# A new order of the vector engine's work, and gathered slots and slot lists kept for two passes by turns, in an attention-pooling recommender kernel

## The chip, the cores and the metric

The kernel runs on one core of one Trainium2 chip. The metric is the device time of one execution in microseconds (us), median of several runs. The engines are named as the profile names them: PE is TensorE, DVE is VectorE, ACT is ScalarE, POOL is GpSimd, SP is SyncE, which here only starts DMAs.

## The reference

For each of 2048 users there is a history of 200 (tag, artist) pairs. The embeddings (64 wide, tables of 12500 rows) are looked up, a small network scores each entry of the history against the user's query, a masked softmax over the history weighs the keys, and a second network gives one probability for the user. Cut to what matters:

```
user_emb = user_table[user_id];  q = tag_table[target_tag]
keys = tag_table[hist_tags] + artist_table[hist_artists]            # 200 x 64 a user
att_in = concat([q, keys, q - keys, q * keys])
h = prelu(att_in @ att_w0 + b0);  h = prelu(h @ att_w1 + b1)        # 80, then 40 wide
score = where(t < seq_length, h @ att_w2 + b2, -1e9)
hist_att = softmax(score) @ keys
z = prelu MLP over concat([user_emb, q, artist_emb, hist_att])      # 256 -> 128 -> 64 -> 1
y = sigmoid(z)
```

## The kernel before

Many ids lie outside the tables and are clipped to the last row, so most entries of a history are the same key. The kernel counts the equal ones and walks only the others. Users are sorted by how many others they have and cut into 16 **groups** of 128, one user a partition. A group is walked in **passes** of 8 slots: one slot is one gathered row for each of the 128 users. A group has as many passes as its longest user needs, at least 2: 15 in group 0, falling to 2 in groups 14 and 15, together 120. A pass has two halves, k = 0 and k = 1, of 4 slots each; nearly every tile exists once for each half.

What a half k of pass i goes through:

- **SP** copies the slot list of the half to `stage[k]` (L443). **POOL** gathers 4 slots by that list into `got[k]` (L561), one indirect DMA a slot. It waits for the list (`s_stage`) and until the slots of the pass before have been used (`s_summed`). The first pass of a group uses other tiles (`first_stage`, `first_got`) and gathers fewer slots.
- **ACT** `lift` copies a flag for each pair of slots and the first slot of each pair into `keys[k]` (L648, L649), after it has waited for the gathers.
- **DVE** `fill` adds the second slots (L1182, two instructions) and multiplies by the query (L1188). This frees `got[k]` and makes `keys[k]`.
- **PE** `turn` transposes the four tiles (L802), ACT copies them out (`turn`, L638; before that `base` L624 sets the sum's start and `hold` L633 keeps the keys for the weighted sum).
- PE `layer0` (L808), ACT `relu0` (L661), DVE `prelu0` (L1200, the 81x512 form), PE `layer1` (L815), ACT `relu1` (L665), DVE `prelu1` (L1200, the 128x256 form), PE `layer2` (L825).

Once a pass: DVE `scores` (L1216, L1219) masks the 8 scores and takes the least with the one carried from before; ACT `exp` (L669, L671); DVE `weigh` (L1225 multiplies one column by the number of copies, L1230 multiplies the held keys by the weights) and `add_up` (L1237, the sum over the slots and the sum so far). DVE `extract` (L1164 to L1173) finds the next 8 slots of every user of the **next** group: a search for the 8 largest codes, a cast, a replacement and a mask. Group 0 has no group before it, and extracts for itself as well.

Once a group, in its first two passes: DVE sets the next group up, `setup_ids` (L1102 to L1123) and `setup_slots` (L1133 to L1153); the second network of the group two before (`mlp_...`) and the user's query run on all engines; ACT and DVE each load a few numbers of the next group into registers (`look_ahead`: four loads on ACT, two on DVE).

All orders are written out by hand, each engine runs its own list, and semaphores join them. PE's order in the loop is turn(0, i), layer1(1, i-1), layer0(0, i), layer2(1, i-1), turn(1, i), layer1(0, i), layer0(1, i), layer2(0, i). ACT's is lift(0, i), relu0(1, i-1), base, hold and turn of half 0, relu1(1, i-1), lift(1, i), relu0(0, i), base, hold, exp(i-1) and turn of half 1, relu1(0, i). DVE's loop before is this:

```
fill_next(0, g, i)
prelu0(1, i - 1)
extract(g + 1, i - first, 1)
prelu1(1, i - 1)
fill_next(1, g, i)
prelu0(0, i)
scores(i - 1, g, r, i - 1 - first)
weigh(i - 1, g, i - 1 - first)
prelu1(0, i)
add_up(i - 1)
```

## Time and profile before

| | before |
|---|---|
| median of 3 runs | 1552.6 us (1548.59 to 1557.15) |
| profiled execution, its own time | 1550.34 us |
| its span, first to last instruction | 1548.5 us |
| granted TensorE clock, mean over the span | 0.607 of full speed |
| start-up until the first `fill` | about 122 us |

A row of the timeline has the start and the duration in us, the engine, the line of the code, the operation, the tiles written and read, how many instructions are merged, and in brackets how long the engine stood idle before, and for what. Idle "for issue" means that the engine waited for nothing that the profile shows: its instruction list was held up by register work, branches or waits long fulfilled. Waits and register work themselves have no rows; they show as such gaps. PE's rows are modelled.

### The profile page before, as it was taken

The numbers are of one execution on the slowest core, as the hardware profiler recorded it, in microseconds if no ns is written. First come the engines' busy times: TensorE is split into PE (matmuls) and PEld (weight loads), VectorE is DVE, ScalarE is ACT, GpSimd is POOL, SyncE is SP. The second block draws the span as 40 slices with busy tenths as digits, with TensorE's granted clock in tenths as the row PEclk, the third lists the DMA queues.
The fourth block names the chain that finished last, engine by engine and source line by source line (L and its number), as shares of the span: only waits on it lengthen the run. The fifth ranks groups of instructions, "written<-read, shape, count | busy, mean of one in ns | idle before, by whom it ended". The sixth has DMA issues, their size and how long they took to land. (4 is left out here: it accounts for less than half of the span.)

```text
span 1548.5 us, 22824 instructions
## 1 busy us (share of the span) xinstructions
PE 1124.1 (73%) x3593; PEld 569.1 (37%) x3594; DVE 1091.9 (71%) x3135; ACT 770.3 (50%) x2086; POOL 918.4 (59%) x967
## 2 busy tenths in 40 slices
PE   0014888869969878868877969879686969677655
PEld 0002343334434434434444434434343434334332
DVE  3816778677777777768767777677777777767765
ACT  2402555545545555554555545545454545455442
POOL 7733776657757746756766647657474647455510
PEclk9999555555565565565555565555556565666675
DMA  7881111411211111111111101112021102011110
GB/s 274 220 308 20 26 25 24 32 18 27 29 25 25 28 24 22 25 29 22 26 30 22 33 15 26 30 19 34 15 35 18 31 15 36 15 28 30 27 16 3
DMA packets 83747, 66.16 MB, mean 43 GB/s; under 512 B 60118, under 2 KB 66902, under 8 KB 82966
## 3 DMA queue, kind: packets, MB, share of 16 engines
q0 software_dynamic: 31232, 35.52, 13.0%
q1 hardware_dynamic: 51730, 24.05, 6.1%
q10 hardware_dynamic: 772, 6.47, 1.0%
q14 instruction: 11, 0.09, 0.0%
q8 instruction: 2, 0.03, 0.0%
HBM read 53.82 MB, written 18.04 MB: 46 GB/s over the span
## 5 line engine op out<-in xcount | busy, mean ns | idle before, releaser
L561 POOL DMA_INDIRECT got<-bank,stage x832 | 796.3, 957 | 518.4 <-issue 248.1
L808 PE MATMUL p<-keys_t,w_keys 128*81 128x512 f32 x480 | 454.8, 1049 | 44.8 <-ACT keys_t L638 44.5
L802 PE MATMUL p_t<-ident,keys 128*128 128x128 f32 x960 | 250.4, 412 | 157.7 <-DVE keys L1188 157.7
L825 PEld LDWEIGHTS p_s<-w,hid 128*128 128x128 f32 x960 | 224.5, 299 | 285.0 <-issue 285.0
L815 PE MATMUL p_1s<-hid,w 81*64 81x256 f32 x960 | 255.3, 622 | 6.3 <-DVE hid L1200 6.3
L661 ACT ACTIVATE neg<-p 81x512 f32<-81x512 f32 x240 | 141.6, 590 | 218.4 <-PE p L808 217.8
L802 PEld LDWEIGHTS p_t<-ident,keys 128*128 128x128 f32 x960 | 179.3, 223 | 170.1 <-DVE keys L1188 169.9
L1200 DVE SCALAR_TENSOR_TENSOR hid<-neg,coslopes,p 81x512 f32<-81x512 f32 x240 | 177.4, 739 | 59.1 <-ACT neg L661 58.6
L825 PE MATMUL p_s<-w,hid 128*128 128x2 f32 x960 | 194.2, 307 | 26.1 <-DVE hid L1200 25.0
L638 ACT ACTIVATE keys_t<-p_t 128x512 f32<-128x512 f32 x240 | 141.0, 588 | 90.1 <-PE p_t L802 90.1
L1200 DVE SCALAR_TENSOR_TENSOR hid<-neg,coslopes,p_1s 128x256 f32<-128x256 f32 x240 | 114.3, 476 | 95.0 <-ACT neg L665 95.0
L808 PEld LDWEIGHTS p<-keys_t,w_keys 128*81 128x81 f32 x480 | 80.3, 226 | 216.9 <-issue 216.9
L633 ACT ACTIVATE held<-keys 128x256 f32 x240 | 98.9, 412 | 116.5 <-DVE keys L1188 110.8
L1182 DVE SCALAR_TENSOR_TENSOR keys<-got,pair 128x64 f32<-128x64 f32 x416 | 98.6, 278 | 70.0 <-ACT keys L649 69.5
L1237 DVE TENSOR_REDUCE held<-part 128x585 f32 x120 | 142.1, 1184 | 0.0
L624 ACT ACTIVATE p<-c_q 81x512 f32 (+1 forms) x240 | 141.2, 588 | 0.0
L1188 DVE TENSOR_TENSOR keys<-keys,query 128x256 f32<-128x256 f32 x240 | 102.3, 426 | 32.9 <-DVE keys L1182 2.8
L665 ACT ACTIVATE neg<-p_1s 128x256 f32<-128x256 f32 x240 | 91.6, 382 | 60.3 <-PE p_1s L815 60.2
L1230 DVE TENSOR_TENSOR part<-held,prob 128x585 f32<-128x585 f32 x120 | 92.5, 771 | 37.5 <-DVE prob L1225 37.5
L648 ACT ACTIVATE pair<-slot_pair 128x2 f32 x240 | 48.1, 200 | 127.2 <-issue 78.0
L815 PEld LDWEIGHTS p_1s<-hid,w 81*64 81x64 f32 x960 | 70.4, 195 | 79.1 <-issue 44.8
L1164 DVE MAX8 top<-codes 128x8 f32<-128x400 f32 x137 | 77.9, 568 | 1.1 <-issue 0.4
(169 smaller groups left out, 850.7 us busy)
## 6 DMA issues: line engine op xcount, KB each, us to landing
got<-bank,stage POOLq DMA_INDIRECT x832, 2.4
bank<-main SPq DMA_DIRECT2D x2, 3104.0 KB
group_row<-sorted_rows SPq DMA_DIRECT2D x17, 204.0 KB
stage<-slot_rows SPq DMA_DIRECT2D x208, 2.0 KB
row_sb<-hist SPq DMA_DIRECT2D x4, 800.0 KB, 27.7
bank<-tag_table SPq DMA_DIRECT2D x1, 3125.0 KB
bank<-artist_table SPq DMA_DIRECT2D x1, 3125.0 KB
main<-tag_table ACTq DMA_DIRECT2D x1, 3104.0 KB
```

The source lines that it names most:

```text
L561: pool.indirect_dma_start(out=tile[k][:, t, :], out_offset=None, in_=bank, in_offset=bass.IndirectOffsetOnAxis(ap=by[k][:, t:t + 1].bitcas ...
L624: act.activation(p_0[k][0:X0, :].rearrange("x (t b) -> x t b", b=P), c_q[:, bass.ds(g % 2, 1), :].broadcast_to([X0, CHUNK, P]), ACT.Copy)
L633: act.activation(held[:, bass.ds((i % 2) * (PASS + 1) + k * CHUNK, CHUNK), 0:E], keys[k][:, :, E:P], ACT.Copy) \
L638: act.activation(keys_t[k][:, :], p_t[k][:, :], ACT.Copy).then_inc(s_keys_t[k], 1)
L661: act.activation(neg_0[k][:, :], p_0[k][0:X0, :], ACT.Relu, scale=-1.0).then_inc(s_neg0[k], 1)
L802: mm = pe.transpose(p_t[k][:, t * P:(t + 1) * P], keys[k][:, t, :], ident[:, :])
L808: pe.matmul(p_0[k][0:X0, :], w_keys[:, :], keys_t[k][:, :], start=False, stop=True, skip_group_check=True).then_inc(s_l0[k], 1)
L815: mm = pe.matmul(p_1[k][s * HALF_P:(s + 1) * HALF_P, :], w_1[:, :], by_parity[:, s], start=True, stop=True)
L825: mm = pe.matmul(p_s[:, c:c + 2], hid_1[k][:, t * P // 2:(t + 2) * P // 2], w_2[:, :], start=True, stop=True)
L1188: dve.tensor_tensor(keys[k][:, :, 0:E], keys[k][:, :, E:P], asked.broadcast_to([P, CHUNK, E]), ALU.mult) \
L1200: dve.scalar_tensor_tensor(hid, neg, coslope, x, ALU.mult, ALU.add).then_inc(done, 1)
L1237: dve.tensor_reduce(so_far, part[:, :, :].rearrange("p t e -> p e t"), AX_X, ALU.add).then_inc(s_sum, 1)
```

## The change

DVE's loop now works on the weighted sum of the pass before last. The sum `weigh` and `add_up` of pass i-2 stand around prelu0(1, i-1); `extract` is cut in two, the search behind fill(1), the rest behind `scores`:

```
fill_next(0, g, first, i)
weigh(i - 2, g)
prelu0(1, i - 1)
add_up(i - 2)
prelu1(1, i - 1)
fill_next(1, g, first, i)
extract_top(g + 1, 1)
prelu0(0, i)
scores(i - 1, g, r, i - 1 - first)
extract_rows(g + 1, i - first, 1)
prelu1(0, i)
```

The multiplication by the number of copies (`times`) is done in the first pass of a group alone. `setup_ids` is cut in five and spread over the first two passes, and the `weigh` and `add_up` of the two last passes of a group move into the first two of the next. DVE's `look_ahead` stands behind prelu1(1) where it stood ahead of it. ACT's `exp` stands behind `turn` of half 1. `hold` waits for `weigh` of two passes before where it waited for `add_up`.

`got` and `stage` are doubled: passes of a group after the first use parity q = 0 and 1 by turns. SP and POOL have the two parities written out, in loops over two passes with a branch for an odd one; ACT and DVE compute q from the pass number and address `got` with it, and ACT counts the landed gathers of both parities.

```diff
-        got = [sb(f"got{k}", [P, CHUNK, E]) for k in range(SLOTS)]
+        stage = [[sb(f"stage{q}{k}", [P, CHUNK], I32) for k in range(SLOTS)] for q in range(2)]
+        got = [sb(f"got{k}", [P, 2, CHUNK, E]) for k in range(SLOTS)]
...
+            def next_pass(q):
+                pool.reg_add(loads[q], loads[q], 16)
+                for k in range(SLOTS):
+                    pool.wait_ge(s_planned, 1)
+                    pool.wait_ge(s_stage[q][k], loads[q])
+                    pool.wait_ge(s_summed[k], turn)
+                    for t in range(CHUNK):
+                        gather(got[k][:, q, t, :], stage[q][k], t, s_got[q][k])
...
-                with pool.Fori(first + 1, end):
-                    pool.reg_add(turn, turn, 1)
...
+                pool.reg_add(turn, turn, 1)
+                next_pass(0)
+                with pool.If(others > 1):
+                    with pool.Fori(0, others // 2):
+                        next_pass(1)
+                        pool.reg_add(turn, turn, 1)
+                        next_pass(0)
+                        pool.reg_add(turn, turn, 1)
...
-                    act.wait_ge(s_sum, i)
+                    act.wait_ge(s_part, i)
...
             def lift_next(k, g, r, first, i):
+                q = (i - first - 1) % 2
                 if k == 0:
-                    act.reg_add(landed, landed, LANDED)
-                lift(k, i, got[k], [(s_got[k], landed)], g, r, i - first)
+                    for n in range(2):
+                        act.reg_add(landed[n], landed[n], lands[n])
+                    act.reg_mov(lands_next, lands[0])
+                    act.reg_mov(lands[0], lands[1])
+                    act.reg_mov(lands[1], lands_next)
+                lift(k, i, got[k][:, bass.ds(q, 1), 0::2, :].rearrange("p a t e -> p (a t) e"),
+                     [(s_got[n][k], landed[n]) for n in range(2)], g, r, i - first)
...
-                    step(1, i, g, i - 1)
+                    step(1, i, g)
+                    exp(i - 1)
...
-            def fill_next(k, g, i):
+            def fill_next(k, g, first, i):
+                q = (i - first - 1) % 2
                 if k == 0:
                     dve.reg_add(summed, summed, 1)
-                fill(k, got[k], s_summed[k], summed, g, i)
+                fill(k, lambda t: got[k][:, bass.ds(q, 1), t, :].rearrange("p a e -> p (a e)"), s_summed[k], summed, g, i)
...
                 fill_first(0, g, first)
                 if before:
+                    weigh(older_pass, g - 1)
                     prelu0(1, first - 1)
-                look_ahead(g)
+                    add_up(older_pass)
+                setup_signs(g + 1)
                 if before:
                     prelu1(1, first - 1)
+                look_ahead(g)
                 fill_first(1, g, first)
+                setup_some(g + 1)
                 prelu0(0, first)
...
                     scores(first - 1, g - 1, r_ago, n_ago)
+                setup_ids(g + 1)
...
                 fresh(g, first, before)
-                setup_ids(g + 1)
+                setup_stamps(g + 1)
                 prelu1(1, first)
-                fill_next(1, g, second)
+                fill_next(1, g, first, second)
+                setup_codes(g + 1)
                 prelu0(0, second)
```

DVE, from the head of its loop; the names are the tiles, `ISA` rows are register work. Before:

```order
L1180 REGISTER_ALU [waits s_planned]
L1182 SCALAR_TENSOR_TENSOR keys<-got,pair 128x64 [waits s_lifted0]
L1182 SCALAR_TENSOR_TENSOR keys<-got,pair 128x64
L1188 TENSOR_TENSOR keys<-keys,query 128x4x64 [waits s_summed0,s_query,s_planned]
L1200 SCALAR_TENSOR_TENSOR hid<-neg,coslopes,p 81x512 [waits s_neg01]
L1164 MAX top<-codes 128x8 [waits s_slots,s_slots_0,s_cut,s_setup,s_planned]
```

DVE, from the head of its loop, now:

```order
L1239 ISA [waits s_planned,s_lifted0]
L1239 ISA
L1239 SCALAR_TENSOR_TENSOR keys<-got,pair 128x64
L1239 ISA
L1239 SCALAR_TENSOR_TENSOR keys<-got,pair 128x64
L1245 TENSOR_TENSOR keys<-keys,query 128x4x64 [waits s_summed0,s_query,s_planned]
L1289 REGISTER_ALU [waits s_planned]
L1292 ISA [waits s_timed,s_sum,s_prob]
L1292 TENSOR_TENSOR part<-held,prob 128x585
L1258 SCALAR_TENSOR_TENSOR hid<-neg,coslopes,p 81x512 [waits s_neg01]
```

Three rows of register work came between the wait for `lift` and the end of fill(0), and `weigh` came between fill(0) and prelu0(1).

DVE, the rest of its loop from prelu0(0) to the branch, before:

```order
L1200 SCALAR_TENSOR_TENSOR hid<-neg,coslopes,p 81x512 [waits s_neg00]
L1216 ISA [waits s_l21,s_carried,s_l20,s_planned]
L1216 SCALAR_TENSOR_TENSOR score<-slot_open,p_s 128x8
L1219 TENSOR_REDUCE least<-score 128x1 [waits s_masked]
L1225 ISA [waits s_prob,s_planned]
L1225 TENSOR_TENSOR prob<-prob,slot_times 128x1
L1230 ISA [waits s_timed,s_sum,s_planned]
L1230 TENSOR_TENSOR part<-held,prob 128x585
L1200 SCALAR_TENSOR_TENSOR hid<-neg,coslopes,p_1s 128x256 [waits s_neg10]
L1237 ISA [waits s_part,s_planned]
L1237 TENSOR_REDUCE held<-part 128x65
```

DVE, the same stretch now:

```order
L1258 SCALAR_TENSOR_TENSOR hid<-neg,coslopes,p 81x512 [waits s_neg00]
L1274 ISA [waits s_l21,s_carried,s_l20,s_planned]
L1274 SCALAR_TENSOR_TENSOR score<-slot_open,p_s 128x8
L1277 TENSOR_REDUCE least<-score 128x1 [waits s_masked]
L1222 CAST top_int<-top 128x8 [waits s_top,s_planned]
L1223 MATCH_REPLACE codes<-top,codes 128x400
L1226 ISA [waits s_whole,s_planned]
L1226 TENSOR_SCALAR slot_rows<-top_int 128x8
L1258 SCALAR_TENSOR_TENSOR hid<-neg,coslopes,p_1s 128x256 [waits s_neg10]
```

The wait for the weights of this pass (`s_prob`) and the two large instructions of the sum left this stretch; what is last before the next fill(0) is prelu1(0).

ACT, the head of its loop, before:

```order
L648 ISA [waits s_turned0,s_got0,s_held0,s_planned]
L648 ACTIVATE pair<-slot_pair 128x2
L649 ACTIVATE keys<-got 128x2x64
L661 ACTIVATE neg<-p 81x512 [waits s_l01]
L624 ACTIVATE p<-c_q 81x512 [waits s_hid00,s_c_q,s_planned]
```

ACT, the head of its loop, now:

```order
L668 ISA [waits s_got10,s_got00,s_planned,s_turned0,s_held0]
L668 ACTIVATE pair<-slot_pair 128x2
L669 ISA
L669 ACTIVATE keys<-got 128x2x64
L687 ACTIVATE neg<-p 81x512 [waits s_l01]
L644 ACTIVATE p<-c_q 81x512 [waits s_hid00,s_c_q,s_planned]
```

One more wait and one more row of register work came into `lift`; five short register instructions at the loop's head are not shown by this list.

## Rows read from the trace of the kernel before

**Rows 1.** The page: engines' busy time; then the gather: count, busy, mean ns, idle.
```profile
PE 1124.1 (73%) x3593; PEld 569.1 (37%) x3594; DVE 1091.9 (71%) x3135; ACT 770.3 (50%) x2086; POOL 918.4 (59%) x967
L561 POOL DMA_INDIRECT got<-bank,stage x832 | 796.3, 957 | 518.4 <-issue 248.1
```

**Rows 2.** Timeline of one pass in group 4's loop, all engines, rows left out.
```profile
761.51 0.48 DVE L1182 SCALAR_TENSOR_TENSOR keys<-got,pair 128x64 f32<-128x64 f32 x2
762.12 0.42 DVE L1188 TENSOR_TENSOR keys<-keys,query 128x256 f32<-128x256 f32 x1
762.47 0.74 DVE L1200 SCALAR_TENSOR_TENSOR hid<-neg,coslopes,p 81x512 f32<-81x512 f32 x1
762.60 1.12 PE L802 MATMUL p_t<-ident,keys 128*128 128x128 f32 x4 [1.38 <-DVE keys L1188]
...
763.65 1.12 PE L815 MATMUL p_1s<-hid,w 81*64 81x256 f32 x4
...
766.74 0.59 ACT L661 ACTIVATE neg<-p 81x512 f32<-81x512 f32 x1 [1.24 <-PE p L808]
...
768.23 1.12 PE L815 MATMUL p_1s<-hid,w 81*64 81x256 f32 x4
...
769.40 0.38 ACT L665 ACTIVATE neg<-p_1s 128x256 f32<-128x256 f32 x1
769.40 0.77 DVE L1230 TENSOR_TENSOR part<-held,prob 128x585 f32<-128x585 f32 x1 [0.32 <-DVE prob L1225]
...
770.09 0.47 DVE L1200 SCALAR_TENSOR_TENSOR hid<-neg,coslopes,p_1s 128x256 f32<-128x256 f32 x1
770.22 0.20 ACT L648 ACTIVATE pair<-slot_pair 128x2 f32 x1 [0.43 <-issue]
...
770.33 0.29 ACT L649 ACTIVATE keys<-got 128x128 f32<-128x128 f32 x1
770.48 1.18 DVE L1237 TENSOR_REDUCE held<-part 128x585 f32 x1
...
771.58 0.47 DVE L1182 SCALAR_TENSOR_TENSOR keys<-got,pair 128x64 f32<-128x64 f32 x2
```

**Rows 3.** Waits: engine, line, waited for, us in total, times, longest.
```profile
POOL got L561 <- DVE keys L1182: 215.1, 56, 10.8
```

**Rows 4.** Timeline of DVE: fill(0) of four passes, three groups.
```profile
157.99 0.44 DVE L1188 TENSOR_TENSOR keys<-keys,query 128x256 f32<-128x256 f32 x1
...
289.21 0.42 DVE L1188 TENSOR_TENSOR keys<-keys,query 128x256 f32<-128x256 f32 x1
...
303.47 0.43 DVE L1188 TENSOR_TENSOR keys<-keys,query 128x256 f32<-128x256 f32 x1
...
792.37 0.42 DVE L1188 TENSOR_TENSOR keys<-keys,query 128x256 f32<-128x256 f32 x1 [0.20 <-DVE keys L1182]
```

**Rows 5.** Timeline of group 4's first two passes, from fill(0) of the first.
```profile
681.29 0.43 DVE L1188 TENSOR_TENSOR keys<-keys,query 128x256 f32<-128x256 f32 x1 [0.20 <-DVE keys L1182]
...
684.91 0.48 DVE L1200 SCALAR_TENSOR_TENSOR hid<-neg,coslopes,p_1s 128x256 f32<-128x256 f32 x1 [2.54 <-ACT neg L665]
...
689.75 1.06 PE L808 MATMUL p<-keys_t,w_keys 128*81 128x512 f32 x2 [0.79 <-ACT keys_t L638]
...
694.58 0.20 ACT L648 ACTIVATE pair<-slot_pair 128x2 f32 x1 [2.62 <-issue]
...
695.63 0.42 DVE L1188 TENSOR_TENSOR keys<-keys,query 128x256 f32<-128x256 f32 x1
...
698.19 0.36 DVE L1102 TENSOR_SCALAR within<-places,group_row 128x200 f32<-128x200 f32 x1
...
699.79 0.35 DVE L1115 TENSOR_TENSOR coded<-some,stamp 128x200 f32<-128x200 f32 x1
...
711.79 0.43 DVE L1188 TENSOR_TENSOR keys<-keys,query 128x256 f32<-128x256 f32 x1
```

**Rows 6.** Group 4's loop, 80 us: busy time of each engine, clock, DMA share, GB/s.
```profile
712.00:792.00 80.00, 73.14 (x224) 36.97 (x224) 59.28 (x160) 46.70 (x127) 60.08 (x64) 0.52 0.18 30
```

More of the change, by code:

```diff
@@ L483, in group, with next_pass @@
                 load_group_row(g + 1)
-                with sp.Fori(first + 1, end) as i:
+                def next_pass(q, n):
                     sp.reg_add(cuts, cuts, 1)
@@ L488, in group @@
                         sp.wait_ge(slots, cuts)
[L489 to L491 removed]
+                        sp.wait_ge(s_got[q][k], landed[q])
+                        load_stage(stage[q][k], s_stage[q][k], column(g, r, n, CHUNK * k))
+                    sp.reg_add(landed[q], landed[q], LANDED)
+                next_pass(0, 1)
+                others = end - first - 2
+                with sp.If(others > 1):
+                    with sp.Fori(0, others // 2) as two:
+                        next_pass(1, 2 * two + 2)
+                        next_pass(0, 2 * two + 3)
+                with sp.If(others % 2 > 0):
+                    next_pass(1, others + 1)
                 if before is not None:
@@ L551, in _ @@
                     in_=row_sb[:, j, :], in_offset=None).then_inc(s_scattered, 16)
-            turn, loads, groups, firsts = (pool.alloc_register(name) for name in ("turn", "loads", "groups", "firsts"))
-            for register in (turn, loads, groups, firsts):
+            turn, groups, firsts = (pool.alloc_register(name) for name in ("turn", "groups", "firsts"))
+            loads = [pool.alloc_register(f"loads{q}") for q in range(2)]
+            for register in (turn, groups, firsts, *loads):
                 pool.reg_mov(register, 0)
@@ L740, in group @@
                 users(g + 1)
-                step(1, first, g, first - 1 if before else None)
+                step(1, first, g)
+                if before:
+                    exp(first - 1)
                 if older:
@@ L1095, in _, with setup_signs @@
             dve.wait_ge(s_ground, 3)
-            def setup_ids(g):
-                by_table = [x[:, :].rearrange("p (n t) -> p n t", n=2) for x in (group_row, some)]
+            def setup_signs(g):
                 dve.wait_ge(s_planned, 1)
@@ L1154, in setup_slots, with extract_top @@
                                          ALU.is_ge, ALU.mult).then_inc(s_setup, 1)
-            def extract(g, n, into):
+            def extract_top(g, into):
                 left = (codes_0, codes)[into]
@@ L1166, in extract, with extract_rows @@
                 dve.reg_add(made, made, 1)
+            def extract_rows(g, n, into):
+                left = (codes_0, codes)[into]
                 dve.wait_ge(s_planned, 1)
@@ L1174, in extract, with fill @@
                                   ALU.bitwise_and).then_inc((s_slots_0, s_slots)[into], 1)
-            def fill(k, tile, done, count, g, i):
+            def extract(g, n, into):
+                extract_top(g, into)
+                extract_rows(g, n, into)
+            def fill(k, slot, done, count, g, i):
                 asked = query[:, bass.ds(g % TURNS, 1), :]
+                dve.wait_ge(s_lifted[k], i + 1)
                 dve.wait_ge(s_planned, 1)
-                dve.wait_ge(s_lifted[k], i + 1)
                 for t in range(0, CHUNK, 2):
-                    ins = dve.scalar_tensor_tensor(keys[k][:, t + 1, E:P], tile[:, t, :], pair[k][:, t // 2:t // 2 + 1],
-                                                   tile[:, t + 1, :], ALU.mult, ALU.add)
+                    ins = dve.scalar_tensor_tensor(keys[k][:, t + 1, E:P], slot(t), pair[k][:, t // 2:t // 2 + 1],
+                                                   slot(t + 1), ALU.mult, ALU.add)
                 ins.then_inc(done, 1)
@@ L1355, in group @@
                 setup_slots(g + 1, 1, dve.snap(next_slots, min_val=0, max_val=PASS - LEAD))
-                weigh(first, g, 0)
                 prelu1(0, second)
+                times(first, g)
                 extract(g + 1, 0, 1)
-                add_up(first)
                 if not before:
@@ L1381, in _ @@
             dve.reg_mov(slots, first_slots(dve, 0))
+            setup_signs(0)
+            setup_some(0)
             setup_ids(0)
+            setup_stamps(0)
+            setup_codes(0)
             setup_slots(0, 0, dve.snap(slots, min_val=0, max_val=PASS - LEAD))
@@ L1397, in _ @@
             mlp_home(GROUPS - 2)
-            weigh(first - 1, GROUPS - 1, n_ago)
+            weigh(first - 1, GROUPS - 1)
             mlp_result(GROUPS - 2)
```

128 lines of the change are left out of this document (64 added, 64 removed).

## The prediction

> **What bounds the kernel now.** I read the page first: PE, DVE and POOL are each busy for 59% to 73% of the span, so no engine is simply full [rows 1]. Then one pass of a long loop in the timeline: fill(0) starts at 761.51 and again at 771.58, a pass of 10.07 us [rows 2]. From fill(0) of group 4's third pass (711.79) to that of the next group's first (792.37) are 8 such intervals, 10.07 each [rows 4, 5].
>
> Two things lie at this length, and the reader should see both. POOL: 8 gathers of 0.957 us, and between two of them 0.30 of issue (248.1 us over 765 such gaps is 0.32), make about 10.1 us a pass [rows 1]. And a ring through DVE: prelu0(0), scores, exp on ACT, `weigh` (which waits 0.32 behind the small product before it), prelu1(0) at 770.09, `add_up` at 770.48, and at its end fill(0) at 771.58 with no idle time [rows 2]. `lift` had ended at 770.33 + 0.29 = 770.62; a wait like those ends some 0.14 later, so fill(0) could have started at 770.76. It stood behind `add_up` for 0.82.
>
> At the change of groups it is otherwise. From the first pass's fill(0) to the second's are 14.34 us, on to the third's 16.16 [rows 5]. In the first interval ACT ends it: its four register loads leave it idle for 2.62 before `lift` [rows 5]. In the second DVE is full of set-up work. POOL is blocked meanwhile, by the single buffer: of all its waits for DVE (215.1 us, 56 times) nearly all are there [rows 3]. That idle time costs little by itself, because in both intervals another engine is later; it costs where POOL comes out of them late.
>
> **The change part by part.** The terms are differences against the profiled execution (1550.3; the median of the runs shown is 1552.6, and I add them to that).
>
> *The loop, what goes.* With `weigh` and `add_up` out of the stretch before fill(0), the ring is the next one, on PE and ACT. From turn(0) at 762.60 through layer1(1), layer0(0), relu0 (766.74), prelu0, layer1(0) (768.23) to relu1(0) at 769.40: 6.80. To the end of `lift` at 770.62: 1.22. Wait 0.14, two adds and a product until 0.06 before the next turn(0): 0.14 + 0.61 + 0.43 + 0.06 = 1.24. In all 9.26 [rows 2].
>
> *The loop, what comes.* (1) `weigh` now stands between fill(0) and prelu0(1), and PE's list has layer1(1) ahead of layer0(0). Before, prelu0(1) followed the product by 0.35. Now `weigh` starts 0.44 behind it (its address is computed while the product runs) and takes 0.69 (769.40 to 770.09), then prelu0 0.74 and 0.13 to PE: layer1(1) at 0.44 + 0.69 + 0.74 + 0.13 = 2.00 behind the product's start; it was 763.65 - 762.12 = 1.53. The ring gets 0.47 longer [rows 2]. (2) q is computed. A wait for the same engine with an address behind it costs 0.32 (769.40's gap); the same without one costs 0.13 (762.12 less 761.51 + 0.48); so an address is about 0.19 [rows 2]. Between the wait for `lift` and the product there are now two such and between the two adds a third that mostly runs beside the first: I take 0.31. In `lift`, `keys` follows `pair` by 0.11; with an address between I take 0.26, and 0.09 for the longer loop head and the second wait [rows 2]. Together 0.55; bounds 0.1 (all hidden behind running instructions) and 0.9 (each at the full 0.19, and more at the loop head, where the gap is already 0.43). The ring is then 9.26 + 0.47 + 0.55 = 10.28. The clock stood at full speed for a few per cent of the loop (mean 0.52, that is 1.2 GHz with short stretches of 2.4) [rows 6], and PE's part shrinks there: I take 10.2.
>
> So the loop does not get shorter: 0.13 longer than 10.07. There are 120 intervals; taking off 16 from first to second, 15 from second to third (or to the next group, for two groups of two passes), 14 from last to first and the end, 74 are left, 12 of them in group 0. 62 x 0.13 = **+8**.
>
> *Group 0.* There a second `extract` stands on the ring between scores and `weigh`: 157.99 to 289.21 are 12 intervals of 10.94 [rows 4]. Now it stands behind `extract_rows`, where DVE has idle time until relu1(0): 12 x (10.2 - 10.94) = **-9**.
>
> *First to second pass.* ACT's register loads stay where they were, so ACT's chain still ends the interval. The fill behind it pays the 0.55. In the chain ahead of it, look_ahead on DVE was covered by the wait of 2.54 before prelu1(1) [rows 5]; now `weigh`, `add_up` and `setup_signs` fill that wait, and the two loads (half of ACT's four, 1.3 us) hold fill(1) back by 1.1. `setup_some` (about 0.6) stands ahead of prelu0(0). PE has other work for most of this; I let 0.4 through, between 0 and 1.5. 16 x 0.95 = **+15**.
>
> *Second to third.* DVE is full here, so what leaves counts: of the set-up from 698.19 to 699.79, 1.60, goes to the first pass [rows 5]. `weigh` and `add_up` of the first pass go on, those of the last pass of the group before come in: no difference, but the wait of about 0.3 for its small product goes. Address work at both fills and the loop's head brings back 0.8. 15 x -1.1 = **-16**.
>
> *POOL's lead.* With two parities POOL gathers through the boundary: 16 gathers need 20.1 us of 14.34 + 16.16 = 30.5. So it comes into the loop with about a pass in hand, and at 10.1 against 10.2 keeps it; the 10.1 of POOL does not bind. What this brings is where POOL was late at a group's first pass: 289.21 to 303.47 is 14.26 [rows 4], where 10.1 would do: -4; smaller ones in other groups I take at -3 in all. **-7**. `stage` is written ahead as well; SP waits far more than it works.
>
> *Start and end.* Two more small DMAs on POOL at the start (under 1 us each, ahead of a wait for DMA) and `weigh` ahead of prelu0 in the tail, against an `add_up` less between the extracts: 0, between -1 and +3.
>
> Sum: 8 - 9 + 15 - 16 - 7 = -9, so 1543; since the boundary's waits were priced rather high, **1542**. The unknown that carries the range is the register work, 74 times between -0.45 and +0.35 around my 0.55, and 16 times more at the second pass.
>
> **The rivals.** *The register work hides* (its address computed while the engine still runs): the ring is 9.3 + 0.47, near 9.8, and POOL's pass in hand covers the difference to 10.1 over a group. 62 x -0.27 = -17, group 0 -14, first to second +6, second to third -22, POOL -7: 1552.6 - 54, about **1500**. For it: an engine with a running instruction takes the next ones in ahead, as prelu1 behind prelu0(1) shows no gap for `add_up`'s address in 770.48 [rows 2]. Against it: here the address work stands behind the wait for `lift`, with nothing running.
>
> *The search stands ahead of prelu0(0)* (slower). `extract_top` (about 0.6) is now between fill(1) and prelu0(0). By my walk it ends about when relu0(0) does (766.74 + 0.59 in the old times), so it costs nothing; but fill(1) has been pushed by `weigh`, layer1(1), relu1(1) and its own address work, and each tenth more of these goes straight into prelu0(0) and the ring. From 0.1 over it counts; at most the whole search, 0.57, less what slack is left: ring 10.7. 62 x 0.63 = +39, group 0 -3, +15, -14, -7: +30, about **1582**.
>
> *The clock rises.* In 80 us of loop in which PE was busy for 73.14, the granted clock was 0.52, so nearly always 1.2 GHz [rows 6]; in the quieter first pass a layer0 took 1.06 instead of some 2 us [rows 5]. Were the new loop at 2.4 GHz, layer0(0) alone would take 0.94 off the ring: 9.3, with 62 x -0.8 = -50, group 0 -20, +15, -16, -7: -78, about **1475**. The Trainium skill, "TensorE: Matmul & The Clock Gate", section "What's actually happening", says that sustained activity releases the throttle and the idle state is the slow one. By that rule a more even PE should be at the high level and the sum would be the rival's. The trace does not bear it out: the busiest stretch has the low level; I give it little.
>
> *The lead does not form*, since the first gather of a group's second pass waits for every fill of the group before, in either parity: then POOL's 10.1 and the ring's 10.2 run in step as now, and only the last -7 is lost: about **1549**.
>
> **How the numbers follow.** The forecast, 1542, with its own range 1525 to 1560: 0.5. Register work hidden: 0.2. Search ahead of prelu0(0): 0.2. Clock: 0.05. No lead: 0.05. A difference under 0.5%, 7.8 us, is about what a measurement of this kernel can tell from none: faster is under 1544.8, slower over 1560.4. The forecast's half is split 0.27 faster, 0.18 same, 0.05 slower; hidden and clock are faster; the search is slower; no lead is same. That gives 0.52, 0.23, 0.25. The range from 1498 to 1580 leaves out the clock's case, the last of the search's and a little of the hidden one.
>
> **What would show it.** Right: fill(0) to fill(0) in the loop between 10.1 and 10.3, in group 0 too; before fill(0) an idle gap that `lift` ends and that grows by about half a us behind the end of `keys`; layer1(1) about 2.0 behind the product; first to second about 15.3, second to third about 15; POOL's long waits for DVE moved into the loop. Wrong: a loop under 9.9 (register work), over 10.5 with prelu0(0) directly behind the search (second rival), a clock well over 0.55 in the loop, or a first-to-second interval over 16.5.

## The result and the profile after

The changed kernel takes 1534.5 us (median of 4 runs, 1526.2 to 1537.9) against 1550.6 for the kernel before (1547.2 to 1557.2 in the same comparison). The ratio is 0.987, 95% interval 0.984 to 0.990. So it is faster, though by less than 2%, and the time lies in the range, but the gain is about twice the one forecast: 1.3% where the prediction had 0.7%. The profiled execution has a span of 1533.4 us, 15.1 less than that of before.

The page after, its engines and the gather, for [rows 1]:

```profile
PE 1142.4 (75%) x3593; PEld 576.4 (38%) x3594; DVE 1090.5 (71%) x3032; ACT 778.0 (51%) x2086; POOL 937.7 (61%) x969
L569 POOL DMA_INDIRECT got<-bank,stage x832 | 809.0, 972 | 464.4 <-issue 248.6
```

No engine is fuller than before, and DVE's busy time is the same to 1.4 us. What changed is where the work stands. One pass of group 4's loop in the timeline after, all engines, rows left out, for [rows 2]:

```profile
714.38 0.48 DVE L1239 SCALAR_TENSOR_TENSOR keys<-got,pair 128x64 f32 x2 [0.79 <-ACT keys L669]
715.00 0.42 DVE L1245 TENSOR_TENSOR keys<-keys,query 128x256 f32<-128x256 f32 x1
715.41 0.77 DVE L1292 TENSOR_TENSOR part<-held,prob 128x585 f32<-128x585 f32 x1
716.09 0.73 DVE L1258 SCALAR_TENSOR_TENSOR hid<-neg,coslopes,p 81x512 f32<-81x512 f32 x1
716.88 1.12 PE L848 MATMUL p_1s<-hid,w 81*64 81x256 f32 x4 [0.29 <-DVE hid L1258]
...
719.88 0.57 DVE L1213 MAX8 top<-codes 128x8 f32<-128x400 f32 x1
719.97 0.59 ACT L687 ACTIVATE neg<-p 81x512 f32<-81x512 f32 x1 [1.19 <-PE p L841]
720.60 0.74 DVE L1258 SCALAR_TENSOR_TENSOR hid<-neg,coslopes,p 81x512 f32<-81x512 f32 x1
721.46 1.12 PE L848 MATMUL p_1s<-hid,w 81*64 81x256 f32 x4
722.63 0.38 ACT L691 ACTIVATE neg<-p_1s 128x256 f32<-128x256 f32 x1
723.05 0.48 DVE L1258 SCALAR_TENSOR_TENSOR hid<-neg,coslopes,p_1s 128x256 f32<-128x256 f32 x1 [0.74 <-ACT neg L691]
723.49 0.20 ACT L668 ACTIVATE pair<-slot_pair 128x2 f32 x1 [0.48 <-issue]
723.66 0.31 ACT L669 ACTIVATE keys<-got 128x128 f32 x1
724.32 0.48 DVE L1239 SCALAR_TENSOR_TENSOR keys<-got,pair 128x64 f32 x2 [0.79 <-ACT keys L669]
724.94 0.42 DVE L1245 TENSOR_TENSOR keys<-keys,query 128x256 f32<-128x256 f32 x1
```

From product to product are 9.94. The end of the pass is what the prediction said: DVE stands idle before fill(0), and `lift` ends that (0.79, it was 0 in [rows 2]). Walk the ring: product to layer1(1) 1.88, layer1(1) to layer1(0) 4.58, to relu1(0) 1.17, to `pair` 0.86, to `keys` 0.17, `keys` itself 0.31, 0.35 from the end of `keys` until fill(0), 0.62 to the product. These add up to 9.94.

The next table holds, for every kernel that ran, the profile cut by the starts of fill(0)'s product (means in us; "start-up" ends at the first of them; "loop" is the 62 passes outside group 0 that are neither first, second nor last of their group; "at 1.2 GHz" is the median of those in which the granted clock never left its low level; the ratio is that to the kernel before, of the runs made beside it).

| kernel | ratio, interval | start-up | 1st to 2nd | 2nd to 3rd | group 0 | loop | at 1.2 GHz | last to next | clock in the loop |
|---|---|---|---|---|---|---|---|---|---|
| before | 1 | 123.4 | 14.64 | 16.29 | 10.93 | 10.12 | 10.06 | 10.77 | 0.52 |
| before, again | | 124.4 | 14.66 | 16.30 | 11.00 | 10.11 | 10.07 | 10.83 | 0.53 |
| after | 0.987 (0.984 to 0.990) | 130.1 | 15.56 | 15.64 | 10.73 | 9.88 | 9.94 | 10.09 | 0.52 |
| after, again | | 127.8 | 15.54 | 15.65 | 10.70 | 9.90 | 9.94 | 10.09 | 0.52 |
| order alone | 0.991 (0.989 to 0.993) | 127.6 | 15.00 | 15.49 | 10.43 | 9.91 | 9.91 | 11.34 | 0.53 |
| buffers alone | 1.005 (1.004 to 1.006) | 130.3 | 15.20 | 16.61 | 11.14 | 10.07 | 10.08 | 10.29 | 0.52 |
| weigh last | 0.952 (0.950 to 0.954) | 128.6 | 15.13 | 16.03 | 10.79 | 9.10 | 9.59 | 9.74 | 0.63 |
| loops by twos | 0.938 (0.935 to 0.940) | 131.5 | 14.93 | 15.41 | 10.55 | 8.92 | 9.14 | 10.03 | 0.63 |
| both of these | 0.938 (0.935 to 0.941) | 129.2 | 14.38 | 15.94 | 10.69 | 8.90 | 9.38 | 9.99 | 0.63 |
| look_ahead back | 0.981 (0.977 to 0.985) | 130.0 | 15.22 | 15.64 | 10.78 | 9.85 | 9.95 | 10.03 | 0.53 |
| search back | 0.990 (0.987 to 0.994) | 130.7 | 15.66 | 15.66 | 11.16 | 9.87 | 9.94 | 10.06 | 0.53 |
| all | 0.910 (0.906 to 0.915) | 130.8 | 12.01 | 16.04 | 10.70 | 8.85 | 9.38 | 10.09 | 0.63 |
| pad 0.36 | 0.958 (0.956 to 0.959) | 129.4 | 15.30 | 15.99 | 10.78 | 9.27 | 9.63 | 9.88 | 0.61 |
| pad 0.66 | 0.974 (0.970 to 0.978) | 126.1 | 14.79 | 15.97 | 10.93 | 9.63 | 10.01 | 9.84 | 0.59 |

The clock is given for the loop alone. Its means over the whole span, 0.648 after and 0.607 before, can't be compared: in the profile of after it reads 1.00 until 290 us, though a layer0 takes 2.00 there as it does at 0.50 in group 4's loop, and not the 1.06 of [rows 5].

### The profile page after: what moved, and what is told of

It is laid out like the page before. It is cut to its first block, busy times and chain, and to the rows that moved or that the text cites. A ratio compares the mean times of both kernels' runs of the same rounds, so it can differ in the third digit from the quotient of the medians.

```text
span 1533.4 us, 23336 instructions
## 1 busy us (share of the span) xinstructions
PE 1142.4 (75%) x3593; PEld 576.4 (38%) x3594; DVE 1090.5 (71%) x3032; ACT 778.0 (51%) x2086; POOL 937.7 (61%) x969
## 4 chain that ended last, share of the span: by engine, by line
PE 26%; DVE 21%; issue 15%; POOL 9%; DVEq 5%; ACT 4%; DMA 4%; ACTq 4%; POOLq 0%; SPq 0%
PE p_1s L848 9%; POOL got L569 9%; PE p L841 8%; DVE hid L1258 5%; PE p_t L835 4%; DMA got<-bank,stage 4%; DVE part L1292 4%; DVE keys L1239 4%; PE p_s L858 3%; ACT keys L669 2%; DVE top L1213 1%; DVEq L1239 1%; DVE held L1299 1%; DVE keys L1245 1%; ACTq L360 1%
## 5 line engine op out<-in xcount | busy, mean ns | idle before, releaser
L569 POOL DMA_INDIRECT got<-bank,stage x832 | 809.0, 972 | 464.4 <-issue 248.6
L841 PE MATMUL p<-keys_t,w_keys 128*81 128x512 f32 x480 | 462.8, 1066 | 1.8 <-ACT keys_t L658 1.3
L858 PEld LDWEIGHTS p_s<-w,hid 128*128 128x128 f32 x960 | 228.6, 303 | 274.0 <-issue 274.0
L848 PE MATMUL p_1s<-hid,w 81*64 81x256 f32 x960 | 259.8, 632 | 42.2 <-DVE hid L1258 41.8
L835 PEld LDWEIGHTS p_t<-ident,keys 128*128 128x128 f32 x960 | 182.6, 227 | 135.6 <-DVE keys L1245 134.5
L858 PE MATMUL p_s<-w,hid 128*128 128x2 f32 x960 | 197.6, 310 | 13.9 <-DVE hid L1258 13.0
L1239 DVE SCALAR_TENSOR_TENSOR keys<-got,pair 128x64 f32 x416 | 100.0, 281 | 142.8 <-ACT keys L669 137.0
L668 ACT ACTIVATE pair<-slot_pair 128x2 f32 x240 | 48.0, 200 | 126.1 <-issue 85.3
L569 POOL DMA_INDIRECT first_got<-bank,first_stage x52 | 49.9, 960 | 59.1 <-issue 53.6
```

What stands on the lines that cost most here:

```text
L569: pool.indirect_dma_start(out=slot, out_offset=None, in_=bank, in_offset=bass.IndirectOffsetOnAxis(ap=by[:, t:t + 1].bitcast(U32), axis=0) ...
L835: mm = pe.transpose(p_t[k][:, t * P:(t + 1) * P], keys[k][:, t, :], ident[:, :])
L841: pe.matmul(p_0[k][0:X0, :], w_keys[:, :], keys_t[k][:, :], start=False, stop=True, skip_group_check=True).then_inc(s_l0[k], 1)
L848: mm = pe.matmul(p_1[k][s * HALF_P:(s + 1) * HALF_P, :], w_1[:, :], by_parity[:, s], start=True, stop=True)
L858: mm = pe.matmul(p_s[:, c:c + 2], hid_1[k][:, t * P // 2:(t + 2) * P // 2], w_2[:, :], start=True, stop=True)
L1239: ins = dve.scalar_tensor_tensor(keys[k][:, t + 1, E:P], slot(t), pair[k][:, t // 2:t // 2 + 1], slot(t + 1), ALU.mult, ALU.add)
```

## The experiments

The theory at this point (A): a ring through PE, ACT and DVE sets the loop at 9.94. In it, 0.35 are `weigh` ahead of prelu0(1), and a few tenths more are register work for the parity. POOL needs 10.0 a pass and keeps off the ring only because it works ahead. The rival (B): POOL itself is the 9.94, or one of the two parts of the change brings the whole gain.

### One part alone

The order alone keeps `got` and `stage` single, with SP and POOL as before:

```
-                lift(k, i, got[k][:, bass.ds(q, 1), 0::2, :].rearrange("p a t e -> p (a t) e"),
-                     [(s_got[n][k], landed[n]) for n in range(2)], g, r, i - first)
+                lift(k, i, got[k][:, 0::2, :], [(s_got[k], landed)], g, r, i - first)
...
-                fill(k, lambda t: got[k][:, bass.ds(q, 1), t, :].rearrange("p a e -> p (a e)"), s_summed[k], summed, g, i)
+                fill(k, lambda t: got[k][:, t, :], s_summed[k], summed, g, i)
```

> The new order of DVE and ACT with got and stage single, POOL and SP as before. Theory A (a ring through PE, ACT and DVE sets the loop at 9.94, and POOL, 8 gathers in 10.0, is off it only because of what it gathered ahead): without parities POOL cannot work ahead, so the loop stays at 10.0 to 10.1 although the ring would be 9.6 without register work; only the changes at the ends of groups are left: ratio to before 0.990 to 1.000. Rival B (the order alone brings the gain, POOL is not near the bound): loop at 9.6, ratio 0.975 or less.

Measured: 0.991, with the loop at 9.91, under the 10.0 to 10.1 of A and far over the 9.6 of B. The timeline of group 4 shows both limits one after the other, DVE's fill(0) and, at the end, ACT's `lift`:

```profile
713.06 0.48 DVE L1203 SCALAR_TENSOR_TENSOR keys<-got,pair 128x64 f32<-128x64 f32 x2 [0.36 <-ACT keys L645]
...
722.58 0.48 DVE L1203 SCALAR_TENSOR_TENSOR keys<-got,pair 128x64 f32<-128x64 f32 x2 [0.36 <-ACT keys L645]
...
732.37 0.48 DVE L1203 SCALAR_TENSOR_TENSOR keys<-got,pair 128x64 f32<-128x64 f32 x2 [0.64 <-ACT keys L645]
...
746.92 0.20 ACT L644 ACTIVATE pair<-slot_pair 128x2 f32 x1 [0.93 <-DMA got<-bank,stage]
```

The first passes of the loop take 9.52 (722.58 - 713.06): this is the ring without parity work, 0.42 shorter than 9.94. Then `lift` waits for the gathers, and passes take about 10: POOL's pace. How far POOL is ahead can be read off as the time from the end of half 0's last gather of a pass on POOL to that pass's `lift` of the first slots (`keys`), group 4, from the second pass on:

```
order alone    13.2  4.7  2.8  2.3  1.9  1.9  1.9  2.0  2.0
before         13.2  4.9  2.8  2.8  2.8  2.8  2.4  2.8  2.8
after          18.1 19.7 18.8 12.8 12.8 12.7 12.7 11.9 11.6
```

About 1.9 is the least seen, the landing itself. So this run's rival B falls: the order alone brings the ring down, and POOL takes the gain back.

The buffers alone: the kernel before with the two parities, SP's and POOL's loops by twos and the computed q, and with the old order of DVE and ACT:

```
-                fill(k, got[k], s_summed[k], summed, g, i)
+                fill(k, lambda t: got[k][:, bass.ds(q, 1), t, :].rearrange("p a e -> p (a e)"), s_summed[k], summed, g, i)
```

> The old order of DVE and ACT with got and stage in two parities, q computed. Theory A: the old ring through weigh and add_up is unchanged, and the address work of fill(0) lies behind add_up, where lift has long ended: loop 10.07 to 10.2, group 0 at 10.9, a few us won where POOL was late at the end of a group: ratio 0.995 to 1.005. Rival B (POOL's single buffer was the bound of the loop before): loop under 10.0, ratio 0.99 or less.

Measured: 1.005, half a per cent slower, with the loop at 10.07 (10.11 and 10.12 before). DVE's rows show that the old ring is untouched and that the address work is free here, since it lies beside `add_up`:

```profile
739.95 0.42 DVE L1224 TENSOR_TENSOR keys<-keys,query 128x256 f32<-128x256 f32 x1
...
748.31 1.18 DVE L1274 TENSOR_REDUCE held<-part 128x585 f32 x1
749.41 0.47 DVE L1218 SCALAR_TENSOR_TENSOR keys<-got,pair 128x64 f32 x2
750.01 0.42 DVE L1224 TENSOR_TENSOR keys<-keys,query 128x256 f32<-128x256 f32 x1
```

So the order alone gives the loop nearly all that it gains in the mean, 10.12 to 9.91 with 9.89 after, and the buffers alone next to nothing. In the loop the parities take POOL off, and cost about as much in register work as POOL had cost. What they bring beyond that lies at the change of groups: from the last pass to the next group it is 11.34 with the order alone and 10.09 after. The ratios of the two, 0.991 and 0.987, have intervals that overlap a little, so it isn't shown that the buffers add to the whole.

### The terms of the ring

`weigh` last: one line moved to the end of the pass before, and its counterparts at a group's ends:

```
                         fill_next(0, g, first, i)
-                        weigh(i - 2, g)
                         prelu0(1, i - 1)
...
                         prelu1(0, i)
+                        weigh(i - 1, g)
```

> The changed kernel with weigh moved from behind fill(0) to the end of the pass before, behind prelu1(0), where DVE stood idle for 0.79 before fill(0). Theory A: prelu0(1) follows the product by 0.35 again, the ring is 0.30 to 0.35 shorter, loop 9.6 to 9.65; POOL, at 10.0 a pass, uses up its lead; 62 x -0.3 = -19, the second pass of a group 0.4 to 0.7 longer (+6 to +10), the first 0.35 shorter (-5): about -16 against the changed kernel, ratio to before about 0.977. Rival B (POOL sets the 9.94): loop stays at 9.9 to 10.0, ratio 0.985 to 0.99.

Measured: 0.952, where 0.977 was expected. At the low clock the pass takes 9.59 (1061.08 to 1070.67 in group 8), as expected, and `weigh` lies in the wait for `lift`:

```profile
1061.08 0.42 DVE L1245 TENSOR_TENSOR keys<-keys,query 128x256 f32<-128x256 f32 x1
...
1068.77 0.48 DVE L1258 SCALAR_TENSOR_TENSOR hid<-neg,coslopes,p_1s 128x256 f32<-128x256 f32 x1 [0.74 <-ACT neg L691]
1069.17 0.77 DVE L1292 TENSOR_TENSOR part<-held,prob 128x585 f32<-128x585 f32 x1
1069.38 0.31 ACT L669 ACTIVATE keys<-got 128x128 f32 x1
1070.05 0.48 DVE L1239 SCALAR_TENSOR_TENSOR keys<-got,pair 128x64 f32 x2
1070.67 0.42 DVE L1245 TENSOR_TENSOR keys<-keys,query 128x256 f32<-128x256 f32 x1
```

So POOL is not the 9.94, and the term of `weigh` is 0.35. The rest of this kernel's gain was not expected: the loop's mean is 9.10, and the clock is at 2.4 GHz for a good part of it (0.63 against 0.52).

Loops by twos: ACT and DVE written out for q = 0 and 1, so that nothing is computed for q:

```
-                with act.Fori(first + 1, end) as i:
-                    lift_next(0, g, r, first, i)
...
+                one_pass(first + 1, 0)
...
+                with act.If(others > 1):
+                    with act.Fori(first + 2, end - 1, 2) as i:
+                        one_pass(i, 1)
+                        one_pass(i + 1, 0)
...
```

> The changed kernel with ACT's and DVE's loops written out for two passes, so that got is addressed by constants and nothing is computed for q. Theory A: the 0.35 of register work between the end of relu1(0) and the product goes: the wait of fill(0) behind lift is 0.14 again, loop 9.6; 62 x -0.33 = -20, 16 first and 15 second passes 0.3 each, -9, some +4 for branches: ratio to before about 0.970. Rival B (POOL sets the loop): 9.9 to 10.0, ratio about 0.985. Rival C (register work was never on the ring; the 0.35 is waiting): gap and loop unchanged.

Measured: 0.938, a larger gain than theory A's 0.970. Passes at the low clock take some 9.15 and 9.36 to 9.42 by turns, and the mean clock is 0.63. PE's layer1 in both halves and the end of the longer pass:

```profile
703.77 1.12 PE L850 MATMUL p_1s<-hid,w 81*64 81x256 f32 x4
...
706.38 0.42 DVE L1247 TENSOR_TENSOR keys<-keys,query 128x256 f32<-128x256 f32 x1
...
708.34 0.30 PEld L850 LDWEIGHTS p_1s<-hid,w 81*64 81x64 f32 x4 [0.33 <-DVE hid L1259]
708.35 1.12 PE L850 MATMUL p_1s<-hid,w 81*64 81x256 f32 x4
...
712.93 1.12 PE L850 MATMUL p_1s<-hid,w 81*64 81x256 f32 x4
...
714.75 0.20 ACT L668 ACTIVATE pair<-slot_pair 128x2 f32 x1 [0.27 <-issue]
714.86 0.29 ACT L669 ACTIVATE keys<-got 128x128 f32<-128x128 f32 x1
...
715.19 0.48 DVE L1241 SCALAR_TENSOR_TENSOR keys<-got,pair 128x64 f32<-128x64 f32 x2 [0.20 <-ACT keys L669]
715.80 0.42 DVE L1247 TENSOR_TENSOR keys<-keys,query 128x256 f32<-128x256 f32 x1
```

`keys` ends at 715.15 and fill(0) starts 0.04 later, where after has 0.35; the loop's head takes 0.27 where after has 0.48, `pair` to `keys` 0.11 for 0.17. So the computed parity and the loop's head cost some 0.6 on the ring. Rival C (waiting, no work) falls. In the other pass fill(0) doesn't hold PE up: the two halves of PE follow each other at 4.58, 9.16 a pass, and no pass at 1.2 GHz is shorter than some 9.13. Whether this floor is PE's own length, as theory A of the next run has it, is not shown: in each half the weights of layer1 (PEld) wait 0.33 for prelu0, so the small ring from layer0 through relu0 and prelu0 to layer1 may set it as well.

The register work has rows of its own when one asks for a single line (min/median/max in ns); the kernel written by twos has none at the same two lines:

```profile
L1239 DVEq FUSED_REGOPS  x520: 53/84/190, 145.8 to 1501.5; - x174
L669 ACTq FUSED_REGOPS  x104: 104/104/112, 145.3 to 1495.0; - x104
L669 ACTq ALU_OP  x104: 35/35/35, 149.8 to 1500.5; - x104
```

Both edits together:

> Both: weigh behind prelu0... at the end of the pass, and the loops of ACT and DVE written out by twos. Theory A (a ring, and under it PE's own list: two halves of 4.58 at 1.2 GHz, 9.16): with the register work out the loop already stands on PE in every second pass, so weigh's place adds little at the low clock: 9.16 in both passes of a pair, where it was 9.13 and 9.38; with the clock as in those runs the ratio to before is 0.930 to 0.938. Rival B (weigh and the register work add up, no floor under them): 9.0 or less at 1.2 GHz, ratio 0.92 or less. Rival C (POOL, 10.0 a pass, has used up its lead in the long groups): no gain, late gathers at the ends of groups, ratio 0.938 to 0.945.

Measured: 0.938, nothing over the loops by twos; 9.38 at the low clock, where 9.16 was expected. DVE's rows of a pass say why:

```profile
706.59 0.29 ACT L669 ACTIVATE keys<-got 128x128 f32<-128x128 f32 x1
706.90 0.76 DVE L1293 TENSOR_TENSOR part<-held,prob 128x585 f32<-128x585 f32 x1
...
707.58 0.48 DVE L1241 SCALAR_TENSOR_TENSOR keys<-got,pair 128x64 f32<-128x64 f32 x2
```

`lift` ends at 706.88, so fill(0) could start at 706.92 and waits for `weigh` until 707.58. The idle time that had hidden `weigh` was, for the larger part, the register work that the other edit removes (some 0.6 of 0.79): two edits that spend the same gap do not add up. Rival C has a part as well: POOL's lead over `lift`, measured as above, falls to between 1.9 and 3.5 by the last passes of groups 1 to 4.

### The other steps

DVE's `look_ahead` back ahead of prelu1(1), as an edit of the changed kernel:

```
                     add_up(older_pass)
+                look_ahead(g)
                 setup_signs(g + 1)
                 if before:
                     prelu1(1, first - 1)
-                look_ahead(g)
```

> The changed kernel with DVE's look_ahead ahead of prelu1(1) in a group's first pass, where it stood before the change. Theory A: its two loads lie in the wait for relu1(1) again, the gap of 1.19 ahead of fill(1) goes, and everything behind it up to ACT's lift of the second pass comes 1.0 to 1.2 earlier: first to second pass 14.4 to 14.6 where it is 15.55, 16 times, -17: ratio to before 0.974 to 0.978. Rival B (ACT's own loads end that interval whatever DVE does): 15.3 to 15.5, ratio 0.984 to 0.987.

Measured: 0.981, between the two forecasts, and its interval overlaps that of after, so the whole time doesn't decide. The first interval does: 15.22, 0.34 shorter, 5 us in all, which is nearer rival B. Fill(1) and ACT's `lift` of the second pass in group 4 after, and then here:

```profile
679.92 0.48 DVE L1239 SCALAR_TENSOR_TENSOR keys<-first_got,pair 128x64 f32<-128x64 f32 x2 [1.19 <-issue]
...
688.13 0.20 ACT L668 ACTIVATE pair<-slot_pair 128x2 f32 x1 [2.72 <-issue]
```

```profile
676.25 0.48 DVE L1239 SCALAR_TENSOR_TENSOR keys<-first_got,pair 128x64 f32<-128x64 f32 x2
...
685.54 0.20 ACT L668 ACTIVATE pair<-slot_pair 128x2 f32 x1 [2.72 <-issue]
```

The gap of 1.19 is gone, yet ACT's four loads (2.72) end the interval as before. Only about a quarter of what the fill gained came through.

`extract_top` back behind `scores`:

```
                         fill_next(1, g, first, i)
-                        extract_top(g + 1, 1)
                         prelu0(0, i)
                         scores(i - 1, g, r, i - 1 - first)
+                        extract_top(g + 1, 1)
```

> The changed kernel with extract_top behind scores, so that nothing stands between fill(1) and prelu0(0). Theory A: the search ended 0.1 before relu0(0), so it cost nothing there, and behind scores it fits into the 0.74 that DVE waits for relu1(0): loop 9.94, ratio to before 0.984 to 0.989. Rival B (it was on the ring, as the second rival of the prediction had it): loop 9.4 to 9.8, ratio 0.97 to 0.98. Rival C (prelu1(0) becomes late instead): loop 10.0 or more.

Measured: 0.990, the loop at 9.94 at the low clock as after. So the search ahead of prelu0(0) costs the ring nothing (after, it ends at 720.45 and relu0(0) at 720.56: 0.11 to spare). It does pay in group 0, where two searches in a row make 11.16 of 10.73. There prelu1(0) stands right behind the second:

```profile
207.34 0.58 DVE L1213 MAX8 top<-codes 128x8 f32<-128x400 f32 x1 [0.23 <-DVE slot_rows L1226]
...
208.71 0.48 DVE L1258 SCALAR_TENSOR_TENSOR hid<-neg,coslopes,p_1s 128x256 f32<-128x256 f32 x1
```

All that had helped, and ACT's loads moved into waits of the second pass:

```
                 queries(g + 1)
-                look_ahead(g)
...
                 base(0, second, g)
+                look_ahead(g)
                 hold(0, second)
...
                 lift_next(1, g, r, first, second, 0)
+                look_ahead_landed(g)
                 relu0(0, second)
```

> weigh last, loops by twos, DVE's look_ahead ahead of prelu1(1), and ACT's four register loads moved from in front of lift of the second pass into ACT's waits inside that pass. Theory A: beside what the two edits of the loop give (about 0.935), the first interval of a group loses the 1.2 ahead of fill(1) and the 2.6 in which ACT only loads: 15 to between 11.5 and 12.5, 16 times, -40 to -56: ratio 0.90 to 0.91. Rival B (another wait ends that interval, PE's work or the gathers of the second pass): 13.5 to 14.5, ratio 0.92 to 0.93.

Measured: 0.910, 1418.8 us, the fastest version here. The first interval falls from 14.38 with both edits of the loop to 12.01, 38 us in all, of which DVE's `look_ahead` may be some 0.34. ACT's `lift` of the second pass now has no gap before it:

```profile
654.50 0.36 ACT L705 ACTIVATE c_q<-p_q,b 81x128 f32 x1 [0.28 <-PE p_q L896]
654.92 0.20 ACT L668 ACTIVATE pair<-slot_pair 128x2 f32 x1
```

### The clock

In "weigh last" the clock rose without being asked. Was that the shorter ring, or the place of `weigh`? An unused memset ahead of fill(0) lengthens the ring again:

```
                         weigh(i - 1, g)
+                        dve.memset(pad[:, :], 0.0)
```

> The kernel with weigh last and, behind it, a memset of 128x360 that nothing uses, some 0.35 on DVE ahead of fill(0). Theory A (the ring's length alone decides; where PE comes near its own 9.16 a pass, the granted clock goes up for stretches, which gave that kernel half of its gain): the ring is 9.95 again, the clock in the loop 0.52 to 0.54 again as in the changed kernel, ratio to before 0.980 to 0.990. Rival B (weigh's new place raised the clock in another way): clock 0.6 or more, loop 9.4 to 9.6 in the mean, ratio 0.96 to 0.97.

Measured: 0.958, 9.63 at the low clock: the memset of 0.36 cost 0.04, since fill(0)'s register work now ran beside it. That is one more sign that this work stood open in the ring, but no answer on the clock. So a longer one:

> As the padded kernel, the unused memset 128x720 (some 0.68). The first pad of 0.36 made the pass only 0.04 longer, since it stood where fill(0)'s address work had stood, which now ran beside it; the rest of this one, 0.32, must come on top. Theory A (the ring's length, through PE's idle time, decides the clock): 9.9 to 9.95 at 1.2 GHz, clock in the loop 0.52 to 0.55, ratio to before 0.980 to 0.988. Rival B (weigh's new place decides it): clock 0.6 or more, loop 9.4 to 9.6 in the mean, ratio 0.965 to 0.972.

Measured: 0.974, 10.01 at the low clock, but a mean of 9.63 and a clock of 0.59. Theory A fails: with a pass as long as before's the clock rises more often than there. Rival B comes close, though it misses each of its numbers by a little (0.6, 9.6, 0.972). But `weigh`'s place can't be all of it, since the loops by twos have 0.63 with `weigh` in its old place. Busy time of PE (the first number behind the length) and the granted clock (behind POOL's) in group 4's loop, after, padded and by twos:

```profile
705.00:784.00 79.00, 72.23 (x224) 36.37 (x224) 59.59 (x153) 46.94 (x128) 58.94 (x62) 0.54 0.17 30
```

```profile
690.90:768.00 77.10, 67.83 (x224) 33.99 (x224) 62.41 (x161) 47.97 (x128) 58.29 (x61) 0.60 0.17 30
```

```profile
681.00:752.00 71.00, 64.70 (x224) 32.07 (x224) 58.47 (x153) 46.73 (x128) 53.97 (x56) 0.64 0.17 30
```

PE's share is 91%, 88% and 91%, at 0.54, 0.60 and 0.64 (before: 73.14 of 80 at 0.52 [rows 6]). It doesn't order the clocks, but says little: the same matmuls take less time when the clock is up, so the clock itself moves the share. The length doesn't order them either: 9.94 has 0.52, 10.01 has 0.59. What decides it stays open. It is worth much: "weigh last" gains 0.35 a pass on its ring and 0.49 more by the clock (9.59 to 9.10).

### The start-up

> The kernel before, unchanged, for its start-up. If the first fill(0) lies at 123 again, the start-up of the changed kernel is 6 to 7 longer because of the change; if it lies at 128 to 131, the profile of before had an early start, and that term of the difference between the two profiles is scatter.

> The changed kernel, unchanged, for its start-up: at 130 again if the start is fixed, elsewhere between 123 and 132 if it scatters.

The first product lies at 123.4 and 124.4 before, and at 127.8 and 130.1 after; in the other ten kernels between 126.1 and 131.5. So the change lengthens the start-up by some 3 to 7 us, and the order alone (127.6) and the buffers alone (130.3) do so too. By which of its steps was not tried.

## Why the prediction was right and wrong

Terms against the means of the two profiles each:

| term | predicted | measured |
|---|---|---|
| loop, 62 passes | +8 | -13.9 |
| group 0 | -9 | -3.0 |
| first to second pass, 16 | +15 | +14.4 |
| second to third, 15 | -16 | -9.8 |
| last pass to next group (POOL's lead) | -7 | -9.9 |
| start and end | 0 | +4.8 |
| sum | -9 | -17.4 |

That the total came as near as this is in part luck: the loop's miss of 22 us was made up for, to three quarters, by three terms that missed the other way (group 0, second to third, start and end: 17 in all).

**The mechanism held in the loop.** The ring through PE and ACT took the place of DVE's, `lift` ends the wait before fill(0), layer1(1) is late behind `weigh`, the parity costs register work there, and POOL is a pass ahead. None of the four rivals holds as it was put. Register work is not hidden (two runs: 0.42 and about 0.6), but the ring of 9.94 lies nearer that rival's 9.8 than the forecast's 10.2, and the loop's mean is at the prediction's own mark for it (under 9.9). The search is off the ring, though by 0.11 only. POOL's lead forms (12.8 against 2.8 in group 4). The loop's clock stayed at 0.52 in both profiles of the changed kernel, so that rival failed for this change. But with `weigh` moved in the same kernel it rose to 0.63. One sign did not come: POOL's long waits for DVE did not move into the loop. Of 187.7 us, 122.8 are still in the second and third passes of the groups and 57.6 in their last; between these they are 0.3 each. That fits a ring shorter than POOL's own pace of 10.0, where the prediction had it longer.

**The failing step is the loop's term**: a ring of 10.28, taken as 10.2, where it is 9.94. All three additions were priced too high. (1) `weigh` ahead of prelu0(1): 0.47, measured 0.35, since prelu0 reaches PE 0.06 behind its end and not 0.13, and `weigh` starts 0.41 behind the product. (2) `lift` and the loop's head: 0.24, measured 0.12. (3) Fill(0) behind `lift`: 0.31 over a wait of 0.14, in all 0.45, measured 0.35; the kernel by twos shows that the bare wait is 0.04. Together 0.34 a pass, of which the allowance for the clock gives back 0.08. Of the 0.55 taken for register work in (2) and (3), 0.33 came. The prediction had named the register work as the unknown that carries the range. It took one gap of 0.32 before `weigh` as the price of an address; the rows of register work have a median of 84 ns. Also, the intervals of 10.07 were not all of the loop: with the passes in which POOL was late, the mean before was 10.12, and 3 us of what POOL's lead brought lies there.

**First to second pass** came out as forecast, and for its reason: the buffers alone lengthen it by 0.55, which is what was taken for the register work, and the order alone by 0.35, where 0.4 was let through; `look_ahead` is 0.34 of that.

**Second to third** was expected to shorten by 1.1 and did by 0.65. What left DVE is there, 14.93 busy before and 13.59 after in group 4 (1.34), but half of it came back as idle time. The runs with one part alone show where: the order shortens the stretch by 0.81, where 1.9 was taken for the work that leaves, and the buffers lengthen it by 0.31, where 0.8 was taken. So the step that failed here is that DVE's work sets the whole of this stretch; what else ends it was not tried.

**Group 0** got its 10.3 in ten passes, but that this meets the forecast is luck: it is not the ring's 10.2. POOL has no lead there, `lift` waits for gathers in most halves (7.6 us in 15 waits between 185 and 265), and in most passes two of the eight gathers take 1.0 and 1.2 instead of 0.94, which makes POOL's pace 10.3. Nor did the wait of 14.26 at its end [rows 4] go: the long interval, 14.75, is now the one before. The prediction put that wait down to POOL. The last gather of half 0 of the last pass and the `lift` that waits for it, after:

```profile
285.49 0.94 POOL L569 DMA_INDIRECT got<-bank,stage  x1 [0.30 <-issue]
...
292.84 0.20 ACT L668 ACTIVATE pair<-slot_pair 128x2 f32 x1 [4.10 <-DMA got<-bank,stage]
```

POOL was done with it at 286.43, 6.4 ahead of `lift`, where the least seen is 1.9. Before, half 1 of that pass waits in the same way (POOL done at 290.45, `lift` at 296.15). So what is late is the landing, and a second buffer doesn't help that. The loads of the next group's rows start just then (285.87 to 287.13); that they are the cause was not tried.

**Start-up** was put at between -1 and +3, and is some 5.

## What to carry to other kernels

When a ring is shortened, price what the shortening itself adds on the new ring. Here the second buffer freed the loop of POOL and put 0.4 to 0.6 of parity arithmetic in its place, and writing the loop out for both parities was worth, with the clock that came with it, nearly four times the change itself (0.987 to 0.938). Idle time in front of a critical instruction may be register work, which shows as the releaser's wait; before hiding work in it, ask for the rows of that line's queue. Two edits that spend the same gap don't add up.

## What the runs showed of the hardware

PE's granted clock in the loop does not follow the length of the pass: it is 0.52 or 0.53 in six kernels with passes of 9.9 to 10.1 at the low clock, and 0.59 to 0.63 in the six with `weigh` last or the loops by twos, one of which has passes of 10.01. The Trainium skill, "TensorE: Matmul & The Clock Gate", section "What's actually happening", has sustained activity release the clock. The busier of the kernels above did not always have it: 91% busy at 0.54, 88% at 0.60. Since the clock moves the share too, this is no test of that rule.

A gather takes 0.94 on POOL, but some take up to 1.5. Over 1.08 were 28 of 884 before and 64 after, 48 of these beside a `weigh`, a DVE instruction that reads two large tiles; the mean went from 957 to 972 ns. The Trainium skill, "GPSIMD Engine Reference", section "Specifications", says that POOL shares its SBUF interfaces with VectorE and that the two contend when a DVE instruction has two SBUF inputs. The counts lean that way: 48 of the 149 gathers beside a `weigh` are over 1.08, and 16 of the other 735. But 101 beside a `weigh` are not, and 40 of the 64 lie for their longest part beside the prelu0 that follows it, so the cause is not shown.
